# Both ternary feed-forwards' weights and six of eight token tiles quantised inside the attention ahead of them

### Which function is being tuned?

```python
def activation_quant(x):      # one scale per token (levels 127 in l1f, 128 in l2f)
    scale = 127.0 / jnp.clip(jnp.max(jnp.abs(x), axis=-1, keepdims=True), EPS, None)
    return jnp.clip(jnp.round(x * scale), -128, 127) / scale
def weight_quant(w):          # one scale per weight matrix
    scale = 1.0 / jnp.clip(jnp.mean(jnp.abs(w)), EPS, None)
    return jnp.clip(jnp.round(w * scale), -1, 1) / scale
# l1f: bitlinear(x, w) = activation_quant(rmsnorm(x)) @ weight_quant(w).T
# l2f: bitlinear(x, w) = act_quant(x) @ weight_quant(w).T; the down product takes act_quant(fwht(h))
x = x + L1_xattn(layernorm(x), ctx)   # l1x, 16 heads of 128, causal self part and 512 context rows
x = x + L1_ffn(layernorm(x))          # l1f, 256 -> 1024 -> 256, silu(gate) * up, then down
x = x + L2_xattn(layernorm(x), ctx)   # l2x, 16 heads of 16, int8 projections
x = x + L2_ffn(layernorm(x))          # l2f, as l1f with a Hadamard transform ahead of down
```

### What was edited?

A helper object, made before an attention that a ternary stage follows, holds the scales, the quantised weights and the quantised token tiles of that stage. ScalarE takes the sizes of the weights in twelve pieces of 128x512, between the attention's units. One matmul and three small VectorE operations in the middle of the attention make the scales. GpSimd quantises the weights in 36 operations on 128x512, each released by a unit's scores (l1x) or maximum (l2x). In batches 1 to 3 the two tiles of the batch before are normalised, scaled and clipped in up to twelve VectorE steps between units, with the logarithm and exponential on ScalarE and the rounding on GpSimd. The stage itself starts with the transposes of six tiles; the last two go through the same steps within its first loop steps and are transposed at step 8. The down weights, which before were made ready beside that loop, are ready too.

```diff
+        ahead = shared_in["following"]
+        SUM_AT = 5
+        VECTOR_AT = {4: 0, 7: 1, 8: 2, 9: 3, 12: 4, 13: 5, 14: 6, 15: 7, 16: 8, 17: 9, 22: 10, 23: 11}
...
+                if ahead and b * NG + n == SUM_AT:
+                    ahead.mean(dve, ps_m[:, D:D + 3 * PIECES])
...
+                    if ahead and b and u in VECTOR_AT:
+                        if u == 4:
+                            dve.wait_ge(moments_ready, b * TB)
+                        ahead.row_vector(dve, b - 1, VECTOR_AT[u])
...
+                if ahead and b:
+                    ahead.row_gpsimd(pool, b - 1)
+                    for n in range(3 * PIECES):
+                        pool.wait_ge(scores_ready, b * U + 20 + n)
+                        ahead.quantise(pool, (b - 1) * 3 * PIECES + n)
...
+                    if ahead and b == 0 and 8 <= u < 8 + 3 * PIECES:
+                        ahead.size(act, u - 8)
+                    if ahead and b and u in (5, 10):
+                        ahead.row_scalar(act, b - 1, u // 5 - 1)
...
+                if ahead and b * NG + n == SUM_AT:
+                    ahead.total(pe, ps_m[:, D:D + 3 * PIECES])
...
+PIECE = 512
+PIECES = C * FF // PIECE
+
+
+class TernaryAhead:
+
+
+    def __init__(self, nc, held, ctx, side, resid, mv, wt, w_loaded, w_count, name, rms, levels):
+        self.nc, self.resid, self.mv, self.rms, self.levels = nc, resid, mv, rms, levels
+        self.wraw = [wt[n] for n in ("gate", "up", "down")]
+        self.w_loaded, self.w_count = w_loaded, w_count
+        small = held.enter_context(nc.sbuf_tensor(f"{name}_ahead_small", [P, 96], F32, side=side))
+        self.var, self.rstd, self.r2, self.amax, self.fx, self.sx = (small[:, T * i:T * (i + 1)] for i in range(6))
+        self.wsize = small[:, 48:48 + 3 * PIECES]
+        self.wsum, self.wmean, self.wscale = (small[:, 64 + 4 * i:67 + 4 * i] for i in range(3))
+        self.ones = held.enter_context(nc.sbuf_tensor(f"{name}_ahead_ones", [P, P], F32, side=side))
+        gate_q = held.enter_context(nc.sbuf_tensor(f"{name}_gate_q", [P, C * FF], BF16, side=side))
+        other_q = self.wraw[0].bitcast(BF16)
+        self.wq = [gate_q, other_q[:, 0:C * FF], other_q[:, C * FF:2 * C * FF]]
+        self.xn = held.enter_context(nc.sbuf_tensor(f"{name}_ahead_xn", [P, TB, D], F32, side=side))
+        self.xq = held.enter_context(nc.sbuf_tensor(f"{name}_ahead_xq", [P, T, D], BF16, side=side))
...
+        self.links = 0
+
+    def link(self, ins):
+        self.links += 1
+        ins.then_inc(self.row_chain, 1)
+
+    def size(self, act, i):
+
+        if i == 0:
+            act.wait_ge(self.w_loaded, self.w_count)
+        if i >= PIECES:
+            act.wait_ge(self.size_ready, i - PIECES + 1)
+        at = i % PIECES * PIECE
+        self.nc.scalar.activation(self.wq[0][:, at:at + PIECE], self.wraw[i // PIECES][:, at:at + PIECE], ACT.Abs,
+                                  accum_out=self.wsize[:, i:i + 1]).then_inc(self.size_ready, 1)
+
+    def total(self, pe, sums):
+        pe.wait_ge(self.ones_ready, 1)
+        pe.wait_ge(self.size_ready, 3 * PIECES)
+        self.nc.tensor.matmul(sums, self.ones[:], self.wsize[:], start=True, stop=True).then_inc(self.sum_ready, 1)
+
+    def mean(self, dve, sums):
+        dve.wait_ge(self.sum_ready, 1)
+        self.nc.vector.tensor_reduce(self.wsum, sums.rearrange("p (i n) -> p i n", i=3), AX_X, ALU.add).then_inc(self.mean_chain, 1)
+        dve.wait_ge(self.mean_chain, 1)
+        self.nc.vector.tensor_scalar(self.wmean, self.wsum, 1.0 / (D * FF), 1e-5, ALU.mult, ALU.max).then_inc(self.mean_chain, 1)
+        dve.wait_ge(self.mean_chain, 2)
+        self.nc.vector.reciprocal(self.wscale, self.wmean).then_inc(self.scale_ready, 1)
+
+    def quantise(self, pool, n):
+
+        i, q, step = n // (3 * PIECES), n // 3 % PIECES, n % 3
+        if n:
+            pool.wait_ge(self.wq_chain, n)
+        else:
+            pool.wait_ge(self.scale_ready, 1)
+        raw = self.wraw[i][:, q * PIECE:(q + 1) * PIECE]
+        if step == 0:
+            ins = self.nc.gpsimd.tensor_scalar(raw, raw, self.wscale[:, i:i + 1], ROUND, ALU.mult, ALU.add)
+        elif step == 1:
+            ins = self.nc.gpsimd.tensor_scalar(raw, raw, ROUND + 1.0, ROUND - 1.0, ALU.min, ALU.max)
+        else:
+            ins = self.nc.gpsimd.tensor_scalar(self.wq[i][:, q * PIECE:(q + 1) * PIECE], raw, ROUND, 0.0, ALU.subtract, ALU.add)
+        ins.then_inc(self.wq_chain, 1)
+
+    def row_vector(self, dve, p, k):
+
+        nc, two = self.nc, slice(TB * p, TB * (p + 1))
+        rstd, r2 = self.rstd[:, two], self.r2[:, two]
+        if k == 0:
+            nc.vector.tensor_scalar_add(self.var[:, two], self.mv[:, two, 1], LN_EPS).then_inc(self.var_ready, 1)
+        if k == 1 and self.rms:
+            dve.wait_ge(self.rstd_ready, p + 1)
+            self.link(nc.vector.tensor_tensor(r2, rstd, rstd, ALU.mult))
+        if k == 2 and self.rms:
+            dve.wait_ge(self.row_chain, self.links)
+            self.link(nc.vector.tensor_tensor(r2, r2, self.mv[:, two, 1], ALU.mult))
+        if k == 3 and self.rms:
+            dve.wait_ge(self.row_chain, self.links)
+            nc.vector.tensor_scalar_add(r2, r2, 1e-6).then_inc(self.r2_ready, 1)
+        if k == 4 and self.rms:
+            dve.wait_ge(self.rms_ready, p + 1)
+            self.link(nc.vector.tensor_tensor(rstd, rstd, r2, ALU.mult))
+        if k in (5, 6):
+            t = TB * p + k - 5
+            if self.rms:
+                dve.wait_ge(self.row_chain, self.links - (k - 5))
+            else:
+                dve.wait_ge(self.rstd_ready, p + 1)
+            if p:
+                dve.wait_ge(self.xq_ready, TB * (p - 1) + k - 4)
+            self.link(nc.vector.tensor_scalar(self.xn[:, k - 5, :], self.resid[:, t, :], self.mv[:, t, 0:1], self.rstd[:, t:t + 1],
+                                              ALU.subtract, ALU.mult))
+        if k == 7:
+            dve.wait_ge(self.row_chain, self.links)
+            self.link(nc.vector.tensor_reduce(self.amax[:, two], self.xn[:], AX_X, ALU.max, apply_absolute_value=True))
+        if k == 8:
+            dve.wait_ge(self.row_chain, self.links)
+            self.link(nc.vector.tensor_scalar(self.fx[:, two], self.amax[:, two], 1e-5, 1.0 / self.levels, ALU.max, ALU.mult))
+        if k == 9:
+            dve.wait_ge(self.row_chain, self.links)
+            nc.vector.reciprocal(self.sx[:, two], self.fx[:, two]).then_inc(self.sx_ready, 1)
+        if k in (10, 11):
+            t = TB * p + k - 10
+            dve.wait_ge(self.rounded, t + 1)
+            nc.vector.tensor_scalar(self.xq[:, t, :], self.xn[:, k - 10, :], ROUND, 127.0, ALU.subtract, ALU.min).then_inc(self.xq_ready, 1)
+
+    def row_scalar(self, act, p, k):
+        nc, two = self.nc, slice(TB * p, TB * (p + 1))
+        if k == 0:
+            act.wait_ge(self.var_ready, p + 1)
+            nc.scalar.activation(self.var[:, two], self.var[:, two], ACT.Ln).then_inc(self.log_ready, 1)
+            act.wait_ge(self.log_ready, p + 1)
+            nc.scalar.activation(self.rstd[:, two], self.var[:, two], ACT.Exp, scale=-0.5).then_inc(self.rstd_ready, 1)
+        if k == 1 and self.rms:
+            act.wait_ge(self.r2_ready, p + 1)
+            nc.scalar.activation(self.r2[:, two], self.r2[:, two], ACT.Ln).then_inc(self.r2_log, 1)
+            act.wait_ge(self.r2_log, p + 1)
+            nc.scalar.activation(self.r2[:, two], self.r2[:, two], ACT.Exp, scale=-0.5).then_inc(self.rms_ready, 1)
+
+    def row_gpsimd(self, pool, p):
+        pool.wait_ge(self.sx_ready, p + 1)
+        for j in range(TB):
+            t = TB * p + j
+            self.nc.gpsimd.tensor_scalar(self.xn[:, j, :], self.xn[:, j, :], self.sx[:, t:t + 1], ROUND, ALU.mult, ALU.add
+                                         ).then_inc(self.rounded, 1)
...
@@ in ternary_feed_forward @@
...
+            def row_factors(lo, hi):
+                up, gate = row["up"][:, lo:hi], row["gate"][:, lo:hi]
+                link(nc.vector.tensor_scalar(up, ahead.fx[:, lo:hi], wmean[:, 1:2], None, ALU.mult))
+                if hadamard:
+                    after(nc.vector.tensor_scalar, up, up, float(FF) ** -0.5, None, ALU.mult)
+                nc.vector.tensor_scalar(gate, ahead.fx[:, lo:hi], wmean[:, 0:1], None, ALU.mult).then_inc(rows_ready, 1)
+
+            ahead.row_vector(dve, last_pair, 0)
+            nc.vector.tensor_copy(ident16[:], ident[:]).then_inc(setup, 1)
             nc.vector.memset(round_at[:], ROUND).then_inc(setup, 1)
-            nc.vector.memset(round_off[:], -ROUND).then_inc(setup, 1)
...
-                nc.vector.tensor_scalar(xq[:, t, :], xn[:, t, :], ROUND, 127.0, ALU.subtract, ALU.min).then_inc(xq_ready, 1)
+            for k in (1, 2, 3):
+                ahead.row_vector(dve, last_pair, k)
+            row_factors(0, EARLY)
+            ahead.row_vector(dve, last_pair, 4)
             for s in range(N + (8 if hadamard else 1)):
+                if s == 0:
```

(152 more changed lines are left out.)

58 lines of the change are left out of this document (17 added, 41 removed).

### Where does the old version spend its time?

How to read it: one execution, slowest core, us unless ns; L and a number is a source line. 1 busy time by engine, 2 the same in 40 slices (tenths; PEclk the granted TensorE clock), 3 DMA queues, 4 the chain that set the end, 5 groups by cost and what they waited for, 6 DMA issues and landing times. The chain is left out here.

```text
span 2008.7 us, 28493 instructions
## 1 busy us (share of the span) xinstructions
PE 1794.8 (89%) x10249; PEld 1230.8 (61%) x10260; DVE 1199.9 (60%) x2536; ACT 791.3 (39%) x1585; POOL 233.1 (12%) x244
## 2 busy tenths in 40 slices
PE   5899999999999999995688883779999999998998
PEld 3455557866875884883455552546757667576555
DVE  4533256657657657666767776776666566664422
ACT  2211154345336336334665664634343343432110
POOL 1022221003003003002100002710000000000112
PEclk9899999999999999997899997989999999998999
DMA  6043020000000000002100003030000000000210
GB/s 244 20 147 129 27 75 1 1 11 1 1 1 11 1 1 1 1 1 95 62 14 12 2 2 145 13 109 11 1 11 1 10 3 1 1 1 1 59 45 34
DMA packets 21771, 65.61 MB, mean 33 GB/s; under 512 B 2960, under 2 KB 6000, under 8 KB 19200
## 3 DMA queue, kind: packets, MB, share of 16 engines
q1 hardware_dynamic: 21632, 63.79, 9.0%
HBM read 62.43 MB, written 1.34 MB: 32 GB/s over the span
## 5 line engine op out<-in xcount | busy, mean ns | idle before, releaser
L686 ACT ACTIVATE l1x_probs<-l1x_ps_s,l1x_small 128x640 f32<-128x640 f32 (+1 forms) x128 | 120.1, 939 | 282.0 <-DVE l1x_small L536 282.0
L534 DVE TENSOR_REDUCE l1x_small<-l1x_ps_s 128x1 f32<-128x640 f32 (+1 forms) x128 | 114.0, 891 | 111.0 <-PE l1x_ps_s L767 111.0
L790 PE MATMUL l1x_ps_o<-l1x_v,l1x_probsT 128*128 128x128 f32 x1408 | 177.9, 275 | 0.0
L686 ACT ACTIVATE l3x_probs<-l3x_masked,l3x_small 128x512 f32<-128x512 f32 x128 | 92.7, 725 | 198.9 <-DVE l3x_small L541 198.9
L790 PEld LDWEIGHTS l1x_ps_o<-l1x_v,l1x_probsT 128*128 128x128 f32 x1408 | 167.5, 192 | 1.4 <-issue 1.4
L541 DVE CUSTOM_DVE_ANT_0 l3x_masked<-l3x_ps_s,weights 128x512 f32<-128x512 f32 x128 | 88.2, 692 | 80.0 <-PE l3x_ps_s L764 80.0
L790 PE MATMUL l3x_ps_o<-l3x_v,l3x_probsT 128*128 128x128 f32 x1024 | 136.0, 276 | 0.0
L764 PE MATMUL l1x_ps_s<-l1x_kT,l1x_qT 128*128 128x512 f32 x256 | 134.5, 608 | 0.0
L764 PE MATMUL l3x_ps_s<-l3x_kT,l3x_qT 128*128 128x512 f32 x256 | 131.8, 597 | 0.0
L790 PEld LDWEIGHTS l3x_ps_o<-l3x_v,l3x_probsT 128*128 128x128 f32 x1024 | 124.6, 192 | 1.5 <-issue 1.4
L1181 PE MATMUL l0f_ps_u<-l0f_xnT,weights 128*128 128x512 f32 (+1 forms) x272 | 124.5, 603 | 0.0
(11 more groups left out here) (412 smaller groups left out, 3472.1 us busy)
## 6 DMA issues: line engine op xcount, KB each, us to landing
l0f_gate<-l0f_gate_rows SPq DMA_DIRECT2D x32, 256.0 KB
weights<-in_ctxT SPq DMA_DIRECT2D x10, 512.0 KB, 4.1
weights<-in_l0f_d SPq DMA_DIRECT2D x1, 2176.0 KB, 23.5
weights<-in_l0f_g SPq DMA_DIRECT2D x1, 2112.0 KB, 15.4
weights<-in_l0f_u SPq DMA_DIRECT2D x1, 2112.0 KB, 19.8
l0x_ctxT<-in_ctxT SPq DMA_DIRECT2D x4, 512.0 KB, 9.0
l0x_ctx<-in_ctx SPq DMA_DIRECT2D x4, 512.0 KB, 9.7
weights<-in_l1x_wq SPq DMA_DIRECT2D x1, 2048.0 KB, 8.5
```

What stands on the lines that cost most here:

```text
L534: c = link(nc.vector.tensor_reduce(negmax[:, u:u + 1], ps_s[:, u % 2, 0:keys(j)], AX_X, ALU.max, negate=True))
L686: nc.scalar.activation(probs[:, u % 2, 0:keys(j)], src, ACT.Exp, bias=negmax[:, u:u + 1], scale=query_rs(u) if rope else -1.0, accum_out=r ...
L790: last = nc.tensor.matmul(ps_o[:, h, :], probsT[:, u % 2, k, :], v[:, k, g * HD:(g + 1) * HD], start=(k == 0), stop=(k == n - 1))
```

### What were the times without the change?

| | |
|---|---|
| median of 3 runs | 2010.87 us (2009.54 to 2013.14) |
| the profiled execution's own time, its span | 2010.51 us, 2008.7 us |
| busy in the span | PE 89%, DVE 60%, ACT 39%, POOL 12% |
| l2f: end of the last moments to the first SiLU | 1231.23 to 1256.26 us |
| granted TensorE clock, 917 to 944 us and 1228 to 1253 us | 0.63 and 0.50 |
| DVE copy or scaling of 128x256 f32; reduction of 128x2048 f32 | 0.41 us; 2.29 us |
| ACT 128x512 activation in l2x; read of its accumulator in l1f | 0.72 us; 0.19 us |

### What happened to the run time?

Change in run time: -1.6%.

The kernel with the change took 1978.03 us (median of 4 runs, 1976.67 to 1980.62) against 2010.72 us before (2009.54 to 2013.14, 4 runs): ratio 0.9837, 95% interval 0.9823 to 0.9852, so 32.7 us or 1.6% less. The profiled execution took 1976.78 us, with a span of 1975.0 us against 2008.7.

What follows compares the result with a forecast made beforehand. The prediction took TensorE to be held up by serial preparation ahead of each ternary stage: 37.5 us gained there, less 14 given back in attentions and loops, makes 23.5 us off, so 1987 us, range 1977 to 1998.

Steps and rivals of the forecast that it cites:

- the gain at the starts: Start of both ternary stages: serial preparation ahead of TensorE shrinks to 6.5 us each, 37.5 us off in all.
- the first attention: First layer's attention: TensorE is busy 96.0 of 97 us, so the added steps should hide, costing 2 us.
- the loops: Loops of both ternary stages: the last two tiles' steps, 2 to 3 us of VectorE work each, half exposed, cost 3 us.
- the second attention: Second layer's attention: chain through VectorE; 7 us of added VectorE and ScalarE work exposed, perhaps 2 more from GpSimd's passes.
- GpSimd beside VectorE: Second layer's attention: GpSimd's 36 quarter-size passes hold VectorE up, costing perhaps 2 us more.
- The slower end: Both attentions: no slack, GpSimd passes stop VectorE (36 us), added steps all exposed (35 us); about 2044 us, chance of slower 0.03.

### Why was the prediction right, and where its terms were off?

**The cause.** The change made the kernel 32.7 us faster (2010.72 to 1978.03 us) because each of the two ternary stages had opened with some 25 us of preparation in which TensorE did next to nothing (in the second stage it was busy for 3.0 of the 25 us from 1228 to 1253 us), and that work now runs in the slack of the attention ahead. From the last moments to the first SiLU the traces show 25.7 us before and 5.8 now in the first ternary stage, 25.0 and 6.2 in the second: 38.7 us off. The preparation was two jobs nearly in series, weights and tokens: with only the weights done ahead the kernel took 1993.87 us and had 17.0 and 15.7 us there, with only the tokens done ahead 1997.08 us and 16.8 and 16.6 us.

**The forecast as a whole** was 1987 us, 23.5 us off, with a range from 1977. The measured time lies 9 us below it and only 1 us inside the range. All four terms erred to the same side: the gain at the starts by 1.2 us, the first attention by 2.5, the loops by 3.6 and the second attention by 2.7.

**The gain at the starts** was forecast as 37.5 us, on the ground that the entry and the stretch from the first transposes to the first SiLU (6.5 us before) must stay. It measured 38.7, so this term was right. The stretch itself shrank, from 6.5 to 5.1 us in the first ternary stage, as the products no longer wait for a second round of clips and transposes.

**The first attention** was forecast to hide its added steps at a cost of 2 us, as TensorE is busy for nearly all of a batch and the others are not. It took 656.2 us before and 655.7 with the change, and 597.9 and 597.5 us from its first exponential to its last. Right in kind, and no cost could be found. The stage's length moved by 3.8 us between runs with the same instructions in it (655.7, 656.0, and 659.5 us without the size sums in the later attention), but ahead of the first exponential: TensorE's granted clock over the stage's first 36 us was 1.00 in the short one and 0.94 in the long one. From the first exponential to the last these runs are within 0.8 us of each other.

**The loops of the ternary stages** are the step that failed. The forecast added 3 us for the last two tiles' steps, and left out that the pass of ScalarE that made the down weights, 2.0 us in the middle of either loop, goes away with the change. In the first ternary stage the loop takes 18.7 us with neither, 20.3 with the tiles' steps, 23.2 when the pass is put back beside them, and 21.0 before, with the pass alone. So the steps cost 1.6 us, as forecast, and the pass had cost 1.9, which is what VectorE's products lose at the pass in both of the kernels that have it; the rest, 0.3 us before and 1.0 with the pass put back, came behind a fall of TensorE's clock in that loop. Net 0.7 us were gained where a loss of 1.5 was forecast. In the second the loop stayed the same, 37.0 and 37.1 us, but for another reason. Four kernels had TensorE at full clock there from at most 1 us behind the first SiLU on: with neither the loop took 35.7 us, with the tiles' steps 35.9 and 35.8, with the pass beside them 36.1. So there the steps cost 0.1 us, where 1.5 was forecast, and the pass 0.2 to 0.3. Before and with the change, TensorE ran at 1.2 GHz for 3.4 and 4.6 of the first 6 us, which cost some 1.1 and 1.3 us. With the pass put back the loop took 37.4 us: ScalarE had waited 0.54 us for TensorE's products ahead of each of the four SiLUs before the pass, so it had slack there.

**The second attention** was forecast to lose 9 us, 7 by added VectorE and ScalarE work and 2 by GpSimd's passes. It lost 6.3 (207.8 to 214.1 us from the first to the last exponential), and that this is near 9 is partly luck: the work cost a third of what was forecast, and a cost that was not in the forecast stood beside it. All the added work together, in a kernel with the same instructions in this attention and, as before, two short stretches at 1.2 GHz, came to 3.0 us (210.8 us). The rows that the forecast used, ScalarE waiting 21.9 of 60 us for maxima, did say that work on the chain would be felt, but the work had been weighed wrongly. ScalarE's twelve sums of weights' sizes cost 1.8 us: six of the twelve stand right ahead of an exponential and delay it by 0.6 us, three of these delays reach TensorE and stay, and with the sums left out those 1.8 us were gone. The token steps on VectorE, 8 us of work by the forecast, cost 0.8 us (208.6 us with only them). GpSimd's 36 passes cost at most 0.6 us directly: with the sums and the passes and no token steps the stretch took 210.4 us, 2.6 above before, and 2.0 of that had come up before the first pass. What remains, about 3.3 us, is TensorE's clock. With the change four short stretches of this attention ran at 1.2 GHz, two before; the kernel with the same instructions and two of them took 210.8 us, and the change run again had four and took 214.1. That is 1.65 us a dip.

The Trainium skill, page "TensorE: Matmul & The Clock Gate", section "A second HAM failure mode: psum-queue depth-cycling", tells of a kernel in which TensorE idles briefly between groups of matmuls often enough for the clock to swing between its two levels. The rows here agree in kind: in this attention TensorE is busy for 50.6 of 60 us, in pieces between waits for the other engines, and the granted clock falls here for short stretches. No run changed the waits alone, so that they bring the falls about is not shown.

**GpSimd beside VectorE.** The forecast took from the start of the first ternary stage, where an operation on 128x8 took 1.85 us beside a pass of GpSimd, that such passes hold VectorE up. It does not carry over to the long operations of the second attention: VectorE's masking maximum stays at 0.686 us with and without the passes (0.687 before). The Trainium skill, "GPSIMD Engine Reference", section "Specifications", says that GpSimd shares its way into SBUF with VectorE and that they contend when VectorE's instruction is in a two-port mode or has two SBUF inputs. The rows agree with it: the operation that was held up, a product of two small tiles, has two SBUF inputs, and the maximum reads its scores from PSUM and has one. Two SBUF inputs are not needed to be held up, though: with only the tokens done ahead, VectorE's second pass over the gate weights, which reads one tile in SBUF, took 2.88 us beside a pass of GpSimd and 1.39 before, and with three fills on GpSimd in place of its passes a scaling of 128x256 took 1.34 us once instead of 0.29. The traces do not name an operation's mode, and no run here changed only the operands.

**What stays open.** Whether the new steps make the dips likelier, or only move them, was not settled. Kernels that share the change's second attention whole or in part had 4, 4, 2, 3 and 1 of them. The two traces of the change have their four at the same distances from the first exponential, 103, 134, 161 and 188 us, within 0.1 us, and the kernel with the same instructions there has only the first two. So some 3 us between executions of this attention are a matter of when the clock falls, and the medians (differences of up to 6 us between kernels that have the change's ternary stages, 4 to 10 us between runs of one) do not resolve it.

**The slower end** (about 2044 us) supposed that every added step would be exposed. The terms of the two attentions and the two loops together came to a loss of 5.2 us, where that case had supposed 71.

### What carries over to other kernels?

When a stage opens with preparation that depends on its weights or on tiles that were ready long before, look in the stage ahead for engines with slack and cut the work into pieces that fit between its units; price each piece by where it lands in the chain, not by its length, since three of twelve equal pieces made the whole cost of their kind here, those whose delay reached TensorE. When work moves, list also what the stage no longer does: a pass that leaves a loop may pay for the steps that enter it. And before a few microseconds are put down to an edit, compare the granted clock of the same stretch in both traces.

### What did the runs show of the hardware that was not expected?

A GpSimd pass over 128x512 was taken as a quarter of the 128x2048 pass, 0.5 us. The groups of GpSimd in the change's trace (durations in ns, min/median/max):

```profile
L1359 POOL TENSOR_SCALAR weights<-weights x20: 612/613/717, 704.4 to 1167.4; 128x512 f32<-128x512 f32 x20
L1361 POOL TENSOR_SCALAR weights<-weights x16: 1922/1922/1923, 707.5 to 1169.2; 128x512 bf16<-128x512 f32 x16
...
L1357 POOL TENSOR_SCALAR weights<-weights,l2f_ahead_small x12: 692/693/980, 1079.2 to 1166.6; 128x512 f32<-128x512 f32 x12
```

From f32 to f32 it is 0.61 to 0.69 us, but the pass that subtracts the rounding constant and writes bf16 takes 1.92 us, three times as long for as many elements. Whether the output type or the pair of operations makes the difference, no run shows. Quantising 128x512 weights on GpSimd in three steps is 3.2 us, of which 1.9 is this one. It could not be seen in the time here: in the first attention each unit releases one pass, and a batch's units are 3.45 us apart on average.

The rounding of eight tiles on GpSimd took 6.41 us before and 4.62 us with only the weights done ahead, when VectorE had no pass over the gate weights beside it. Before, the two tiles that were rounded beside these passes took 1.44 and 1.56 us; the others, and all eight with the weights done ahead, took 0.48 to 0.63 us each.
